# Cross attention of a Perceiver layer: key tiles taken in threes between scores and values, with eight buffers for the exponentials

### What does this kernel compute?

```python
# x (2, 512, 512) normalized, context (2, 8192, 512), 16 heads of 32, float32; mask is all ones here
q, k, v = query @ Wq.T + bq, key @ Wk.T + bk, value @ Wv.T + bv      # split into heads
att = einsum('bhqd,bhkd->bhqk', q, k) / sqrt(32)
att = where(mask == 0, -inf, att)
out = einsum('bhqk,bhkd->bhqd', softmax(att, -1), v)
x = x + out @ Wo.T + bo
# ...
x = x + window_attention(layernorm(x))
x = x + experts(layernorm(x)) + shared(layernorm(x))
```

### What does the change do?

TensorE takes the tiles of a group in runs of 2, then twenty times 3, then 2 (edges 0, 2, 5, 8, ..., 59, 62, 64) instead of 32 runs of 2. A run issues its scores, which still go seven ahead, waits for the exponentials of its tiles, and then does the values of its tiles and the sums of a kept tile. The buffers PR become eight; the last two lie behind RC in memory, and the first exponential into them waits until the stores of the keys have landed. The ring of six banks, the lead of seven, and the order and shapes of the exponentials stay.

```diff
--- before.py
+++ after.py
@@ -288,7 +288,9 @@
         NM, BATCH = BG * GT * J, 2 * J
         KVB, QSB = 4 * 16, 4 * 16
         LEAD, RING, OUTB, SUMB = 7, 6, 7, 6
-        BUFS, KEPT = 6, [13, 27, 41, 55]
+        BUFS, KEPT = 8, [13, 27, 41, 55]
+        EDGES = [0, 2] + list(range(5, GT - 2, 3)) + [GT - 2, GT]
+        RUNS = [(bg, a, z) for bg in range(BG) for a, z in zip(EDGES, EDGES[1:])]
         ADDED = [q for q in range(GT) if q not in KEPT]
         MARKS = len(ADDED) - 2
 
@@ -329,9 +331,10 @@
             RM = s4.enter_context(nc.sbuf_tensor("RM", [P, KK], F32))
             NEGATED = s4.enter_context(nc.sbuf_tensor("NEGATED", [P, KK], F32R))
 
-        PR = [sb(f"PR{i}", [P, J, SQ]) for i in range(BUFS)]
+        PR = [sb(f"PR{i}", [P, J, SQ]) for i in range(BUFS - 2)]
         AC = [[sb(f"AC{x}{h}", [P, J, SQ]) for h in range(2)] for x in range(2)]
         RC = sb("RC", [P, SQ])
+        PR += [sb(f"PR{i}", [P, J, SQ]) for i in range(BUFS - 2, BUFS)]
 
         def exact_max_sync(sp):
             with sp.If(sp.value_load(flag[0:1, 0:1]) == 0):
@@ -487,16 +490,16 @@
             for m in range(LEAD):
                 score(m)
             pe.wait_ge(s_vs, (NC_ALL + 1) * KT)
-            for p in range(BG * GT // 2):
-                bg, q = divmod(2 * p, GT)
-                for m in range(p * BATCH + LEAD, min((p + 1) * BATCH + LEAD, NM)):
+            for bg, first, end in RUNS:
+                for m in range((bg * GT + first) * J + LEAD, min((bg * GT + end) * J + LEAD, NM)):
                     score(m)
-                pe.wait_ge(s_exp, 8 * p + 8)
-                values(2 * p)
-                values(2 * p + 1)
-                if q + 1 in KEPT:
-                    kept_sums(bg, q + 1)
-                if bg and q == 4:
+                pe.wait_ge(s_exp, (bg * GT + end) * J)
+                for q in range(first, end):
+                    values(bg * GT + q)
+                for q in range(first, end):
+                    if q in KEPT:
+                        kept_sums(bg, q)
+                if bg and first == 5:
                     denominator(bg - 1)
             pe.wait_ge(s_wo, 16)
             pe.wait_ge(s_norm, 2 * BG - 2)
@@ -528,6 +531,9 @@
             for u in range(NM // 2):
                 tile, hp = divmod(u, 2)
                 bank = 2 * u % RING
+                if hp == 0 and tile == BUFS - 2:
+                    for s in range(2):
+                        act.wait_ge(s_kvst[s], STORES * NC_ALL // 2 + 1)
                 if hp == 0 and tile >= BUFS:
                     buffer_free(tile - BUFS)
                 if halved(u):
```

### Where does the old version spend its time?

How to read it: one execution, slowest core, us unless ns; L and a number is a source line. 1 busy time by engine, 2 the same in 40 slices (tenths; PEclk the granted TensorE clock), 3 DMA queues, 4 the chain that set the end, 5 groups by cost and what they waited for, 6 DMA issues and landing times.

```text
span 2734.0 us, 39026 instructions
## 1 busy us (share of the span) xinstructions
PE 2702.6 (99%) x14209; PEld 1776.6 (65%) x14209; DVE 2355.2 (86%) x1808; ACT 1875.7 (69%) x2754; POOL 103.3 (4%) x51
## 2 busy tenths in 40 slices
PE   8999999999999999999999999999999999999998
PEld 5888888888544444444444444467756788888887
DVE  7778778776799999999999999967759888888896
ACT  5454454443799999999999999825621677777775
POOL 1000000000000000000000000000000400000000
PEclk9999999999999999999999999999999999999999
DMA  6676676677655555565556565331352999999995
GB/s 223 217 267 232 233 268 228 236 267 242 179 134 137 130 139 137 132 141 131 141 125 143 127 143 125 94 107 63 109 193 89 359 358 345 348 347 348 348 343 195
DMA packets 246371, 555.14 MB, mean 203 GB/s; under 512 B 20162, under 2 KB 86082, under 8 KB 216892
## 3 DMA queue, kind: packets, MB, share of 16 engines
q1 hardware_dynamic: 242636, 544.74, 62.5%
q0 software_dynamic: 3584, 8.39, 1.4%
HBM read 424.93 MB, written 128.12 MB: 202 GB/s over the span
## 4 chain that ended last, share of the span: by engine, by line
PE 96%; DVE 2%; DMA 1%; ACT 1%; issue 0%; POOL 0%; SPq 0%; DVEq 0%; POOLq 0%
PE PS L454 20%; PE PS L465 17%; PE PS L2114 13%; PE PS L735 12%; PE PS L2059 10%; PE PS L782 6%; PE PS L1024 6%; PE PS L1114 2%; PE PS L472 2%; PE PS L724 1%; PE PS L279 1%; PE PS L1082 1%; PE PS L761 1%; PE PS L2153 1%; DMA RAW<-in_gw 1%; PE PS L1047 1%
## 5 line engine op out<-in xcount | busy, mean ns | idle before, releaser
L575 DVE TENSOR_TENSOR AC<-AC,PR 128x2048 f32<-128x2048 f32 x448 | 988.5, 2285 | 1.6 <-ACT PR L536 1.0
L536 ACT ACTIVATE PR<-PS 128x512 f32<-128x512 f32 x1024 | 567.4, 610 | 54.2 <-PE PS L454 41.8
L454 PEld LDWEIGHTS PS<-QS,KS 128*128 128x128 f32 x2048 | 364.0, 187 | 332.8 <-ACT PR L540 182.4
L454 PE MATMUL PS<-QS,KS 128*128 128x512 f32 x2048 | 562.3, 415 | 0.6 <-ACT PR L540 0.5
L540 ACT ACTIVATE PR<-PS 128x1024 f32<-128x1024 f32 x512 | 502.4, 1051 | 0.0
L465 PE MATMUL PS<-PR,VC 128*32 128x512 f32 x4096 | 492.5, 598 | 0.7 <-ACT PR L536 0.7
L633 DVE TENSOR_TENSOR WL<-RAW,WH 128x2048 fp32r<-128x2048 f32 x192 | 436.4, 2287 | 60.9 <-ACT WH L628 60.9
L628 ACT ACTIVATE WH<-RAW 128x2048 fp32r<-128x2048 f32 x192 | 362.2, 1913 | 12.5 <-PE PS L1114 5.2
L465 PEld LDWEIGHTS PS<-PR,VC 128*32 128x32 f32 x4096 | 106.8, 109 | 216.3 <-issue 169.9
L2114 PE MATMUL PS<-WVH,CL 128*128 128x512 f32 x512 | 199.3, 389 | 1.6 <-DVE bv_s L1922 1.6
L735 PE MATMUL PS<-WL,XEH 128*128 128x512 f32 x512 | 200.5, 392 | 0.0
(11 more groups left out here) (306 smaller groups left out, 3941.6 us busy)
## 6 DMA issues: line engine op xcount, KB each, us to landing
KS<-kh_d SPq DMA_DIRECT2D x256, 256.0 KB
RAW<-in_gw SPq DMA_DIRECT2D x64, 1024.0 KB, 5.7
RAW<-in_up_w SPq DMA_DIRECT2D x64, 1024.0 KB, 5.5
RAW<-in_down_w SPq DMA_DIRECT2D x64, 1024.0 KB, 5.4
kh_d<-KH SPq DMA_DIRECT2D x32, 1024.0 KB, 4.8
kl_d<-KL SPq DMA_DIRECT2D x32, 1024.0 KB, 9.5
v_d<-VS SPq DMA_DIRECT2D x128, 256.0 KB, 5.8
KS<-kl_d SPq DMA_DIRECT2D x128, 256.0 KB
```

The lines of the kernel that those rows point to most:

```text
L454: pe.matmul(PS[:, m % RING, :], KS[N % 2][:, j, t * P:(t + 1) * P], QS[bg % 2][:, j, :], start=True, stop=True).then_inc(s_s, 1)
L536: nc.scalar.activation(PR[tile % BUFS][:, 2 * hp + jj], PS[:, bank + jj, :], ACT.Exp, scale=SCALE).then_inc(s_exp, 1)
L575: v.tensor_tensor(a[i % 2][:], a[i % 2][:], p[:], ALU.add).then_inc(s_acc, 1)
```

### How fast was the old version?

| | |
|---|---|
| time, median of 3 executions | 2732.49 us (2732.47 to 2735.35) |
| profiled execution: own time, span | 2735.77 us, 2734.0 us |
| granted clock of TensorE | 0.997 of full speed |
| TensorE matmul busy | 2702.6 us, 99% of the span |
| VectorE busy | 2355.2 us, 86% |
| ScalarE busy | 1875.7 us, 69% |
| exponentials, one bank (line 536) | 1024, 610 ns each |
| exponentials, two banks (line 540) | 512, 1051 ns each |
| additions into AC (line 575) | 448, 2285 ns each |
| chain that ended last: values (465), scores (454) | 17%, 20% of the span |

### What was predicted before the run?

The prediction took ScalarE, starved by the six-bank ring during three tiles of values, to set the pace: 80 double runs x 2.34 us = +187 us, giving 2920 us, range 2880 to 2950 us.

### Faster or slower?

Run time went up by 7.1%.

The changed kernel takes 2929.1 us (median; 2927.2 to 2930.4) against 2733.6 us for the kernel before in the same session: ratio 1.0715, 95% interval 1.0701 to 1.0728, some 195 us slower. The prediction was 2920 us in a range of 2880 to 2950 us.

A forecast was written before the change was run, and what follows sets the result against it.

The forecast's parts named there:

- the sum: Cross attention, six tiles: 3 x 3.76 us ScalarE work plus 2.94 us, 14.2 against 11.9 us; 80 double runs, +187 us.
- The ring of banks nearly suffices: Cross attention before the change: ScalarE holds 2.80 us of work against 2.99 us, lacking 0.2 us per 3.96 us batch.
- The gap: From ScalarE turning to the fourth single until the next batch's score feeds it: 2.99 us, 3.85 with a third tile.
- The stock: ScalarE's work left in the ring: even end 2.80 us (1.05 us idle), odd end 1.96 us (1.89 us idle).
- The switches between scores and values: About 0.5 us of TensorE's time removed at each of 80 switches turns into waiting, as ScalarE sets the pace.
- The two buffers more free nothing that is waited for: Exponentials' buffers in the cross attention: two more bring no gain, since nothing waits for them.
- VectorE would stop a gain after some 7 us: VectorE, busy 129.8 of 130 us with additions, would limit any gain to some 7 us, at 2725 us.

### Why was the prediction right, and nine microseconds short?

The main cause: in a run of three tiles TensorE makes no scores for 2.71 us of values, and ScalarE, fed from six banks, runs dry behind every one of the 160 long runs. It waits for scores 153.4 us in 80 waits on paired exponentials and 105.0 us in 79 waits on single ones, where the kernel before had 41.8 us of visible waits in all of the stage. Six tiles take 14.35 us where they took 11.88 us; 80 times the difference is 198 us, and the kernel became 195 us slower. What ScalarE can still take from the banks when TensorE turns to the values (its stock) depends on where the run ends: behind a run that ends on an even tile it is one single exponential, two pairs and one single, behind one that ends on an odd tile four singles, as the next pair lacks its second bank. Moving singles and pairs so that the stock of an even end stands behind every run, with the runs of three kept, took the kernel from 2929.1 to 2859.1 us. That isolates the odd ends' share. The even ends' share rests on the sum and on the runs of four, which all end even: four tiles took 9.46 us where gap less stock gives 9.43 us.

Point by point:

- The ring of banks nearly suffices in the kernel before, where ScalarE lacks 0.2 us per batch of two tiles. This is the step from which the rest follows. TensorE's matmuls were busy 99% and the chain was TensorE's alone, which looks as if fewer switches must be a gain. But four single exponentials that are fed last 2.07 us (read in the changed kernel); in the kernel before they lasted 2.27 to 2.30 us in nearly every batch. A missing 0.2 us inside a merged row was the sign that the stock of scores was used up to the end.
- The gap, from ScalarE's release of the last bank before the values to the first exponential on a new score, becomes 3.85 us with the third tile. Mis-sized by 0.05 to 0.1 us. Behind an odd end it is 1220.73 to 1224.68, 3.95 us; behind an even end 3.90 us (from the fourth single, 0.49 us before the pairs at 1228.41, to 1231.82). So six tiles took 14.35 us and not 14.2 us; the 0.13 us beyond the unrounded 14.22 us, times 80, are 10 us, about the nine that were missing between 2920 and 2929 us.
- The stock is 2.80 us behind an even end and 1.96 us behind an odd one. Shown: waits of 0.92 us behind an even end, on singles, and of 1.83 us behind an odd one, on 80 pairs, in the changed kernel; and with singles and pairs placed by the run the kernel took 2859.1 us, with all 160 waits on singles, where 2855 to 2862 us were expected.
- The switches between scores and values that the change removes turn into waiting. The net was a loss, and runs of four tiles, with 128 switches fewer than before in place of 80, gave 2932.9 us, no gain. What a switch would save if ScalarE kept up was not measured by itself. The prediction's estimate of 0.5 us is too high, for it holds a wait: in the kernel before, the weights of a batch's last score were loaded at 1208.66 us, 0.2 us later than the seven ahead of it set the pace, because its bank was not free sooner. The chain shows another part of it: 16, 24 and 32 value passes last 1.85, 2.71 and 3.57 us, which is 0.1075 us a pass and 0.13 us once. The Trainium skill, page "TensorEngine Tiling (Array Packing)", section "Key Properties", says that changing the tiling mode drains TensorE; the 0.13 us at the entry into 128 x 32 weights fits that, though no run here isolates the drain.
- The two buffers more free nothing that is waited for. Shown with the threes: with six buffers the kernel took 2929.4 us, and ScalarE's waits were the same. Eight buffers with runs of two were not run, nor six in their old place with the threes.
- VectorE would stop a gain after some 7 us. Not tested, as there was no gain to stop, and the 7 us do not follow from the row that they were read from: 0.2 us idle in 130 us are 1.6 us over the stage. From 710 to 1750 us VectorE was busy 1030.6 of 1040 us, 9.4 us idle with the start of the stage. In the changed kernel VectorE went from 129.8 to 110.9 us busy in 130 us, with waits for exponentials, so it was not what slowed the changed kernel.

The lengths of the exponentials carried the sum. The Trainium skill, page "ScalarE: Activation LUTs", section "What ACT_TABLE_LOAD costs", gives an activation with immediate scale and bias as 186 ns plus 0.833 ns a column; an estimate from that is 613 ns for 512 columns and 1039 ns for 1024. This trace agrees with 610 and 1051 ns. The page has back-to-back activations overlap by about 93 ns; here starts stood 0.49 and 0.91 us apart, an overlap of 0.12 and 0.14 us, and the measured spacing is what the sum used.

### What carries over to other kernels?

Where a producer alternates between feeding a ring and other work, compare two times: from the release of the last slot before the other work to the first refilled slot that the consumer can use, and the work that the consumer has in the ring then. Lengthening the other work is free only up to the difference. Here it was 0.2 us short already, and what a longer run added to the gap was lost, whatever was saved at the switches. A consumer that takes slots in pairs loses a slot that stands alone at the end: by which tile a run ends, that was 0.84 us of stock here, and placing the single steps there brought back 70 of the 195 us without changing any work.

### What was not expected of the hardware?

Letting the scores run eight ahead instead of seven brought 24 us where 39 were reckoned: the two scores that follow a release and the two that ScalarE's pair needs made the gap 4.42 us, 0.15 us more than the sum of the single steps taken from the kernel before. Short gaps between TensorE and ScalarE put together from rows of another order were too short by 0.05 us behind an even end and 0.10 us behind an odd one in the changed kernel, and by 0.1 and 0.15 us with the lead of eight. What that remainder consists of, the runs don't tell.
